# A Mamba-2 block and a Hadamard-rotated FFN on eight cores: counting drained PSUM banks one by one, moving weight splits between two engines, and delaying one load and its statistics

## The chip, the cores and the metric

The kernel runs as one program on the 8 cores of a Trainium2 chip. Cores 0 to 3 are one die, cores 4 to 7 the other. No core waits for another. The time is device microseconds (us) of the slowest core. Engines are named as in the profile: PE is TensorE, DVE is VectorE, ACT is ScalarE, POOL is GpSimd, and SP is SyncE, which issues DMAs.

## The reference

```python
x = L0_attn_u                                  # (1, 2048, 512), float32
x = x + attn(layernorm(x))
x = x + ffn(layernorm(x))

def attn(u):                                   # Mamba-2: 64 heads of 16, state 128, convolution of 4 taps
    z, xBC, dt_raw = split(u @ in_proj_w.T)    # 1024, 1280, 64 columns
    xBC = silu(causal_conv4(xBC) + conv_b)
    xs, B, C = split(xBC)                      # 1024, 128, 128
    dt = softplus(dt_raw + dt_bias);  A = -exp(A_log)
    y = chunked_scan(xs, dt, A, B, C) + xs * D # a recurrence over all earlier tokens
    yg = y * silu(z)
    yn = yg * rsqrt(mean(yg * yg) + 1e-5) * norm_weight
    return yn @ out_proj_w.T

def ffn(x):                                    # fwht is the normalised Walsh-Hadamard transform
    x = fwht(x * SU_ug) / 64
    h = silu((x @ W_gate.T) * s_gate) * ((x @ W_up.T) * s_up)     # 2048 columns
    return ((fwht(h * SU_dp) / 64) @ W_down.T) * s_down
```

## The kernel before

Each core computes 256 output tokens, which it calls its own, and needs the scan's state from all tokens before them. It gets no state from a neighbour: it recomputes the state from 1792 earlier tokens (zeros and a mask stand for tokens that don't exist). The scan phase therefore has an **own stage** (the projection, convolution and local scan of 256 own tokens) and then four **blocks** of earlier tokens, numbered 0 to 3, of 512, 512, 512 and 256 tokens (`SIZES`). Block 0 also carries the scan over the four own chunks. A second phase does the output projection and the FFN.

Precision is held by splitting each float32 operand into a high part in float32r (`xt_hi`, `w_hi`, made by ACT) and a low part (`xt_lo`, `w_lo`, the difference). One projection tile is then 12 matmuls: four slices k of the model dimension, each hi·hi, lo·hi and hi·lo (`products`, L1303 to L1305).

Every block b is a row of ten steps i on PE: `project(b, i)` into one of two PSUM banks `pj`, and behind it whatever is listed for the step. What is listed is written out by hand in tables:

- `NORM_AT` gives the step at which the normalised tokens for block b+1 (called group g = b+2, since group 0 is the own tokens) are transposed on PE, one slice k at a time (`transpose_norm`, L1281). ACT copies the high part (`high_part`), DVE subtracts the low part (`low_part`, L974). For group 3, slices 0 and 3 go to bank `t_ps`, slices 1 and 2 to bank `s_ps`. For group 4 all go to `t_ps`.
- `ROT_SLOTS` gives the steps at which a tile of the down weight is rotated by a Hadamard matmul into `t_ps` (`rotate`, L1297).
- `ROWS_AT` gives the steps at which a sub-block of 128 tokens of the block before is transposed into rows (`rows`, L1399 and L1401, in `s_ps` and `x_ps`). DVE weighs it (`weigh`, L1064) and PE adds it to the state (`add_rows`, L1415).
- `AFTER_SUM` gives the step after which the sums of decays run (`decay_sums`, L1370 and L1372). They need `d_a`, the last result of `finish_dt` on DVE, which is the second half of softplus (L1006 to L1044).

Engines run their instructions strictly in program order and meet by semaphores. DVE's order inside a step of a block is: `finish_dt` if i is 7, then `weigh`, then `low_part`, then the taps of the convolution (`conv`, L989), then `start_dt` if i is 4. The wait of a rotation counts all low parts whose step is not later than its own: `rotate(1, 5)` waits for the low parts of slices 0 and 1 of group 3, though slice 1 went to the other bank. The wait of a transposition counts all slices before it.

In the own stage SP queues the weight tiles in the order they are used and puts the load of the second group of tokens (1 MB, `load_u(1)`) behind the fourth. ACT makes each tile's high part, POOL the low part (`low_weights`, L497), and behind `low_weights(3)` POOL computes the inverse root for the second group (`root(1)`, L486 to L492) from statistics that DVE takes in `norm(1)` (L959 and L964), just ahead of the own tokens' softplus. In block 3 POOL also makes the low parts of the output weights (`low_out`, L612, eight times), whose high parts ACT makes in the same steps (`high_out`, L811). `copy_z` (L747) applies silu to the gate projection and waits until all eight tiles of it are done.

## Time and profile before

| what | value |
|---|---|
| median of 3 runs | 396.81 us (395.58 to 396.9) |
| the profiled execution, its own time | 398.6 us |
| span of its slowest core (core 6), first to last instruction | 396.8 us |
| spans of the eight cores | 390.4 to 396.8 us |
| busy on core 6: PE, DVE, ACT, POOL | 338.6, 262.5, 210.9, 144.7 us |
| mean granted PE clock on core 6 | 0.947 |

All rows further down are of core 6, with times from the start of its span. A row of a timeline reads: start, duration, engine, line of the kernel, operation, tile written <- tiles read, shape, count, and in brackets how long the engine had been idle before it and what released it. Rows of one line and tile that follow each other are merged. The own stage runs to about 60 us, the blocks to about 282 us, the second phase to the end. Granted clock 1.00 is PE's 2.4 GHz, 0.50 is 1.2 GHz.

### The profile page before, as it was taken

To read this page: it belongs to the slowest core of one execution; us is meant where nothing else is said; L and a number is where in the kernel's file an instruction comes from. 1 tells how busy PE (TensorE), PEld (TensorE's weight loads), DVE (VectorE), ACT (ScalarE), POOL (GpSimd) and SP (SyncE) were. 2 spreads that over 40 slices of the span, in tenths; PEclk is the share of its full clock that TensorE was granted. 3 is DMA by queue.
4 is the path that set the end of the run, shared out by engine and by line. 5 is a ranking of instruction groups with operands and counts; after the bars stand their busy time and mean duration, and the time that the engine had idled before them with its cause. 6 is when DMAs were issued, how large, how long until landed. Compare 5 with 4: busy or idle time off the path is not lost. (4 is left out here: it accounts for less than half of the span.)

```text
span 396.8 us, 5838 instructions; the slowest of 8 cores (390.4 to 396.8 us)
## 1 busy us (share of the span) xinstructions
PE 338.6 (85%) x2044; PEld 272.3 (69%) x2044; DVE 262.5 (66%) x451; ACT 210.9 (53%) x388; POOL 144.7 (36%) x180
## 2 busy tenths in 40 slices
PE   0668988998999895989999789955779999999994
PEld 0557876686867673756777567645456599999993
DVE  2489993597979675685689946695566455444424
ACT  1356657972727562368634675364054665566531
POOL 3558231355542311102253206233202257555640
PEclk9979998999999897899999899977989998999999
DMA  7995212000015100001110331070056557454201
GB/s 159 310 312 126 68 24 58 6 7 2 7 32 181 29 0 15 12 2 53 53 55 1 136 144 40 28 212 0 0 171 228 188 212 236 161 161 124 63 0 53
DMA packets 22788, 36.38 MB, mean 92 GB/s; under 512 B 4840, under 2 KB 6120, under 8 KB 22760
## 3 DMA queue, kind: packets, MB, share of 16 engines
q1 hardware_dynamic: 20888, 34.68, 27.2%
q0 software_dynamic: 1872, 1.34, 2.1%
q8 instruction: 16, 0.26, 0.3%
q14 instruction: 12, 0.10, 0.1%
HBM read 31.89 MB, written 4.92 MB: 93 GB/s over the span
## 5 line engine op out<-in xcount | busy, mean ns | idle before, releaser
L1303 PE MATMUL pj<-xt_hi,w_hi 128*128 128x512 f32 (+4 forms) x204 | 83.0, 407 | 9.9 <-ACT even_blocks L695 4.5
L1305 PE MATMUL pj<-xt_hi,w_lo 128*128 128x512 f32 (+4 forms) x204 | 74.4, 365 | 0.0
L1304 PE MATMUL pj<-xt_lo,w_hi 128*128 128x512 f32 (+4 forms) x204 | 74.3, 364 | 0.0
L1303 PEld LDWEIGHTS pj<-xt_hi,w_hi 128*128 128x128 f32 (+1 forms) x204 | 40.6, 199 | 21.4 <-issue 11.8
L989 DVE SCALAR_TENSOR_TENSOR even_blocks<-raw,scan_vectors,even_blocks 128x256 f32<-128x256 f32 (+1 forms) x84 | 51.9, 682 | 2.6 <-ACT even_blocks L717 2.4
L1304 PEld LDWEIGHTS pj<-xt_lo,w_hi 128*128 128x128 f32 (+1 forms) x204 | 40.7, 200 | 8.1 <-issue 3.5
L1305 PEld LDWEIGHTS pj<-xt_hi,w_lo 128*128 128x128 f32 (+1 forms) x204 | 40.4, 198 | 6.2 <-issue 0.4
L716 ACT ACTIVATE raw<-pj 128x512 f32<-128x512 f32 (+1 forms) x36 | 19.6, 544 | 45.1 <-PE pj L1305 45.0
L989 DVE SCALAR_TENSOR_TENSOR odd_blocks<-raw,scan_vectors,odd_blocks 128x512 f32<-128x512 f32 x54 | 41.1, 820 | 0.9 <-ACT odd_blocks L717 0.7
L1996 PE MATMUL gu_ps<-xt_hi,gu_w_hi 128*128 128x256 f32 x128 | 36.6, 286 | 0.9 <-DVE xt_lo L1899 0.9
L512 POOL COPY halo<-raw 128x3 f32<-128x3 f32 x27 | 8.3, 308 | 78.0 <-ACT even_blocks L717 40.4
L1998 PE MATMUL gu_ps<-xt_hi,gu_w_lo 128*128 128x256 f32 x128 | 36.6, 286 | 0.0
L1997 PE MATMUL gu_ps<-xt_lo,gu_w_hi 128*128 128x256 f32 x128 | 36.5, 285 | 0.0
L1727 POOL TENSOR_TENSOR gu_w_lo<-gu_w_raw,gu_w_hi 128x512 fp32r<-128x512 f32 x16 | 21.4, 1342 | 31.4 <-ACT gu_w_hi L1762 30.8
L1064 DVE TENSOR_TENSOR x_weighted<-x_ps,decay_to_end 128x1024 f32<-128x1024 f32 x13 | 15.9, 1222 | 20.0 <-PE x_ps L1401 19.9
L1908 DVE SCALAR_TENSOR_TENSOR z<-gu_ps,ffn_vectors,z 128x256 f32<-128x256 f32 x16 | 7.7, 484 | 31.4 <-ACT z L1817 31.4
L1415 PE MATMUL st_ps<-x_weighted,b_rows 128*128 128x512 f32 x56 | 26.5, 598 | 1.2 <-DVE x_weighted L1064 1.0
L1996 PEld LDWEIGHTS gu_ps<-xt_hi,gu_w_hi 128*128 128x128 f32 x128 | 25.0, 195 | 1.7 <-DVE xt_lo L1899 1.1
L1997 PEld LDWEIGHTS gu_ps<-xt_lo,gu_w_hi 128*128 128x128 f32 x128 | 25.0, 195 | 0.5
L1998 PEld LDWEIGHTS gu_ps<-xt_hi,gu_w_lo 128*128 128x128 f32 x128 | 25.0, 195 | 0.0
L506 POOL COPY raw<-halo 128x3 f32<-128x3 f32 x36 | 15.7, 439 | 21.7 <-DVE odd_blocks L989 15.6
L1733 POOL TENSOR_TENSOR w_lo<-dn_w_raw,w_hi 128x512 fp32r<-128x512 f32 x16 | 21.2, 1324 | 5.0 <-ACT w_hi L1771 5.0
(257 smaller groups left out, 774.3 us busy)
## 6 DMA issues: line engine op xcount, KB each, us to landing
gu_w_raw<-in_w_gate SPq DMA_DIRECT2D x16, 256.0 KB, 3.4
gu_w_raw<-in_w_up SPq DMA_DIRECT2D x16, 256.0 KB, 3.9
dn_w_raw<-rotated_dram SPq DMA_DIRECT2D x16, 256.0 KB, 2.7
u_tiles<-in_u SPq DMA_DIRECT2D x3, 1024.0 KB, 13.9
odd_blocks<-in_w_in SPq DMA_DIRECT2D x10, 256.0 KB, 12.5
rotated<-in_w_down SPq DMA_DIRECT2D x8, 256.0 KB, 2.8
rotated_dram<-rotated SPq DMA_DIRECT2D x8, 256.0 KB, 2.0
u_tiles<-in_w_out SPq DMA_DIRECT2D x2, 1024.0 KB, 7.6
```

The lines of the kernel that those rows point to most:

```text
L716: nc.scalar.activation(raw[:, ci % NSL, HALO:HALO + size], src[:, 0:size], ACT.Copy)
L989: ins = nc.vector.scalar_tensor_tensor(acc, raw[:, ci % NSL, k:k + size], cw[:, t, k:k + 1], acc, ALU.mult, ALU.add)
L1064: nc.vector.tensor_tensor(heads(xw[n % 2]), heads(src[:]), ew[b % 2][:, 1 + s, :].unsqueeze(2).broadcast_to([P, NH, HD]), ALU.mult).then_i ...
L1303: nc.tensor.matmul(dst, hi_w[:, k, 0:m], hi[:, k], start=(k == 0), stop=False)
L1304: nc.tensor.matmul(dst, hi_w[:, k, 0:m], lo[:, k], start=False, stop=False)
L1305: ins = nc.tensor.matmul(dst, lo_w[:, k, 0:m], hi[:, k], start=False, stop=(k == KD - 1))
L1415: ins = nc.tensor.matmul(st_mem[:, h * 512:(h + 1) * 512], b_rows[n % 2][:], xw[n % 2][:, h * 512:(h + 1) * 512], start=(s == 0), stop=(s ...
L1727: nc.gpsimd.tensor_tensor(wgu_lo[:, r, 1], gu_raw[:, e % GU_RAW, 1], r32(wgu_hi[:, r, 1]), ALU.subtract).then_inc(u_lo, 1)
L1733: nc.gpsimd.tensor_tensor(wd_lo[:, n % DRING], dn_raw[:, n % DN_RAW], r32(wd_hi[:, n % DRING]), ALU.subtract)\
L1996: nc.tensor.matmul(dst, wgu_hi[:, r, half, k, :], xh_hi[:, k, :], start=(k == 0), stop=False)
L1997: nc.tensor.matmul(dst, wgu_hi[:, r, half, k, :], xh_lo[:, k, :], start=False, stop=False)
L1998: ins = nc.tensor.matmul(dst, wgu_lo[:, r, half, k, :], xh_hi[:, k, :], start=False, stop=(k == KD - 1))
```

## The change

Five edits, named here as the prediction names them.

- **Low parts by bank.** `rotate` no longer counts the low parts of steps (1, 5) and (1, 7), which are the slices in `s_ps`. `transpose_norm(3, 3)` waits for slice 0 alone, the one that had its bank.
- **Low parts ahead of softplus's end.** `finish_dt` stands behind `low_part` at step (1, 7), moves to step (2, 6) behind `weigh` and ahead of `conv` in block 2, and to step (3, 6) ahead of everything in block 3. The sums of block 2 run after step 8 instead of 9 (`AFTER_SUM`).
- **Output weight splits on DVE.** `low_out` is DVE's, in the last part of the scan phase: two ahead of block 3's first `weigh`, three behind the second, one behind the last `add_state`, two between the last products.
- **Second tokens later.** SP queues `load_u(1)` behind the seventh weight tile, DVE takes `norm(1)` between the second and third pair of own convolution tiles, and POOL runs `root(1)` behind `low_weights(7)`.
- **copy_z.** The gate's silu of pair q waits for 2q+2 tiles instead of all eight.

```diff
-AFTER_DT, AFTER_SUM = 2, (9, 9, 9, 8)
+AFTER_DT, AFTER_SUM = 2, (9, 9, 8, 8)
 ...
-                if p == 3:
+                if p == 6:
                     load_u(1)
 ...
                 low_weights(p)
-                if p == 3:
+                if p == 7:
                     root(1)
 ...
-                    if b == NBK - 1 and i:
-                        low_out(i - 1)
 ...
-                act.wait_ge(z_done, TI)
+                act.wait_ge(z_done, 2 * q + 2)
 ...
-            norm(1)
             dve.wait_ge(o_u, 1)
             start_softplus(w2, w3, w4)
             conv_own(0)
             conv_own(1)
+            norm(1)
             conv_own(2)
 ...
                 for i in range(2, NB + 1):
-                    if i == 7:
+                    if b == NBK - 1 and i == 6:
                         finish_dt(b)
                     if (b, i) in ROWS_AT:
                         weigh(b - 1, ROWS_AT[b, i])
                     if (b, i) in NORM_AT:
                         low_part(b + 2, NORM_AT[b, i])
+                    if (b, i) in ((1, 7), (2, 6)):
+                        finish_dt(b)
 ...
             add_state(b - 1)
+            low_out(0)
+            low_out(1)
             weigh(b, 0)
             weigh(b, 1)
+            low_out(2)
+            low_out(3)
+            low_out(4)
             add_state(b)
+            low_out(5)
             for q in range(TI // 2):
+                if q >= 2:
+                    low_out(4 + q)
 ...
+                elif g == 3 and k == 3:
+                    pe.wait_ge(xt_lo_done, g * KD + 1)
                 elif g:
                     pe.wait_ge(xt_lo_done, g * KD + k)
 ...
-                pe.wait_ge(xt_lo_done, KD * 3 + sum(slot <= (b, i) for slot in NORM_AT))
+                drained = [(slot[0] - 1) * KD + k + 1 for slot, k in NORM_AT.items() if slot <= (b, i) and slot not in ((1, 5), (1, 7))]
+                pe.wait_ge(xt_lo_done, KD * 3 + max(drained))
```

The order of DVE in block 1, steps 6 to 8, before. `xt_lo1<-s_ps` is the low part of slice 2 of group 3, `dt_work` and `d_a` are `finish_dt`.

```order
L1064 TENSOR_TENSOR x_weighted<-x_ps,decay_to_end0 128x1024
L989 SCALAR_TENSOR_TENSOR even_blocks<-raw,scan_vectors,even_blocks 128x512 x6
L1006 TENSOR_SCALAR dt_work2<-dt_work4 128x256
L1008 SCALAR_TENSOR_TENSOR dt_work2<-dt_work2,dt_work4 128x256 x3
L1009 SCALAR_TENSOR_TENSOR dt_work2<-dt_work2,dt_work3 128x256
L1010 TENSOR_SCALAR dt_work4<-dt_work0 128x256
L1011 SCALAR_TENSOR_TENSOR dt_work1<-dt_work2,dt_work4 128x256
L1042 TENSOR_TENSOR dt_work1<-dt_work1,mask 128x256
L1044 TENSOR_TENSOR d_a<-dt_work1,scan_vectors 128x256
L974 TENSOR_TENSOR xt_lo1<-s_ps,xt_hi1 128x512
```

The same place after (line numbers below `low_out` are 8 lower).

```order
L1056 TENSOR_TENSOR x_weighted<-x_ps,decay_to_end0 128x1024
L981 SCALAR_TENSOR_TENSOR even_blocks<-raw,scan_vectors,even_blocks 128x512 x6
L966 TENSOR_TENSOR xt_lo1<-s_ps,xt_hi1 128x512
L998 TENSOR_SCALAR dt_work2<-dt_work4 128x256
L1000 SCALAR_TENSOR_TENSOR dt_work2<-dt_work2,dt_work4 128x256 x3
L1001 SCALAR_TENSOR_TENSOR dt_work2<-dt_work2,dt_work3 128x256
L1002 TENSOR_SCALAR dt_work4<-dt_work0 128x256
L1003 SCALAR_TENSOR_TENSOR dt_work1<-dt_work2,dt_work4 128x256
L1034 TENSOR_TENSOR dt_work1<-dt_work1,mask 128x256
L1036 TENSOR_TENSOR d_a<-dt_work1,scan_vectors 128x256
```

The low part moved ahead of the nine instructions of `finish_dt`.

POOL's order in the own stage before: the weight splits (L497) and the root of the second group (L486 to L492).

```order
L497 TENSOR_TENSOR w_lo<-odd_blocks,w_hi 128x512 x2
L486 TENSOR_SCALAR var_eps<-mean_var 128x4
L490 TENSOR_TENSOR rstd<-var_eps,neg_half 128x4
L491 TENSOR_TENSOR minus_mean_rstd<-mean_var,rstd 128x4
L492 TENSOR_SCALAR minus_mean_rstd<-minus_mean_rstd 128x4
L497 TENSOR_TENSOR w_lo<-odd_blocks,w_hi 128x512 x5
L542 DMA rotated<-in_c_dr 128x4x512
```

And after.

```order
L497 TENSOR_TENSOR w_lo<-odd_blocks,w_hi 128x512 x6
L486 TENSOR_SCALAR var_eps<-mean_var 128x4
L490 TENSOR_TENSOR rstd<-var_eps,neg_half 128x4
L491 TENSOR_TENSOR minus_mean_rstd<-mean_var,rstd 128x4
L492 TENSOR_SCALAR minus_mean_rstd<-minus_mean_rstd 128x4
L497 TENSOR_TENSOR w_lo<-odd_blocks,w_hi 128x512
L542 DMA rotated<-in_c_dr 128x4x512
L497 TENSOR_TENSOR w_lo<-odd_blocks,w_hi 128x512 x2
```

Four splits moved ahead of the root, and three now stand behind it instead of seven.

DVE's order at the end of the scan phase before: L1071 is `add_state`, L1064 `weigh`, L1252 and L1255 the last products and sums of y.

```order
L1071 TENSOR_TENSOR state<-st_ps,state 128x1024
L1064 TENSOR_TENSOR x_weighted<-pj,decay_to_end1 128x1024
L1064 TENSOR_TENSOR x_weighted<-x_ps,decay_to_end1 128x1024
L1071 TENSOR_TENSOR state<-st_ps,state 128x1024
L1252 TENSOR_TENSOR z<-t_ps,z 128x512
L1252 TENSOR_TENSOR z<-s_ps,z 128x512
L1252 TENSOR_TENSOR z<-x_ps,z 128x512
L1255 TENSOR_TENSOR y<-y,z 128x512
```

And after, with the eight splits (L1121, `w_lo<-u_tiles`) between them.

```order
L1063 TENSOR_TENSOR state<-st_ps,state 128x1024
L1121 TENSOR_TENSOR w_lo<-u_tiles,w_hi 128x512 x2
L1056 TENSOR_TENSOR x_weighted<-pj,decay_to_end1 128x1024
L1056 TENSOR_TENSOR x_weighted<-x_ps,decay_to_end1 128x1024
L1121 TENSOR_TENSOR w_lo<-u_tiles,w_hi 128x512 x3
L1063 TENSOR_TENSOR state<-st_ps,state 128x1024
L1121 TENSOR_TENSOR w_lo<-u_tiles,w_hi 128x512
L1260 TENSOR_TENSOR z<-t_ps,z 128x512
L1260 TENSOR_TENSOR z<-s_ps,z 128x512
L1121 TENSOR_TENSOR w_lo<-u_tiles,w_hi 128x512
L1260 TENSOR_TENSOR z<-x_ps,z 128x512
L1263 TENSOR_TENSOR y<-y,z 128x512
```

The first two splits now stand ahead of the first `weigh`, the next three ahead of the last `add_state`, and POOL has none of them.

## Rows read from the trace of the kernel before

**Rows 1.** Whom PE waited for: line, releaser, us in total, times, longest.

```profile
PE pj L1370 <- DVE d_a L1044: 4.8, 2, 4.2
...
PE t_ps L1297 <- DVE xt_lo L974: 4.3, 1, 4.3
...
PE s_ps L1399 <- ACT even_blocks L734: 4.1, 1, 4.1
PE t_ps L1281 <- DVE xt_lo L974: 3.0, 1, 3.0
...
PE s_ps L1399 <- DVE xt_lo L974: 2.0, 1, 2.0
...
PE pj L1303 <- ACT decay_to_end L819: 1.1, 1, 1.1
```

**Rows 2.** Windows: stretch, busy time of each engine, granted PE clock, DMA share, GB/s.

```profile
154.10:160.90 6.80, 6.09 (x12) 4.14 (x13) 0.57 (x1) 0.60 (x1) 0.00 (x0) 0.50 0.10 39
...
327.20:337.90 10.70, 10.70 (x68) 10.08 (x67) 6.14 (x10) 5.91 (x14) 8.15 (x6) 0.81 0.70 221
```

**Rows 3.** Timeline of PE in block 1, steps 6 to 8.

```profile
155.87 1.42 PE L1303 MATMUL pj<-xt_hi,w_hi 128*128 128x512 f32 x1
...
161.40 0.27 PE L1399 MATMUL s_ps<-ident,odd_blocks 128*128 128x128 f32 x1
...
162.30 0.48 PE L1303 MATMUL pj<-xt_hi,w_hi 128*128 128x512 f32 x1
...
165.14 0.59 PE L1415 MATMUL st_ps<-x_weighted,b_rows 128*128 128x512 f32 x1
```

**Rows 4.** Timeline of DVE in block 1, steps 5 to 7.

```profile
153.97 0.69 DVE L974 TENSOR_TENSOR xt_lo<-s_ps,xt_hi 128x512 fp32r<-128x512 f32 x1
162.58 1.23 DVE L1064 TENSOR_TENSOR x_weighted<-x_ps,decay_to_end 128x1024 f32<-128x1024 f32 x1 [7.92 <-PE x_ps L1401]
...
171.44 0.68 DVE L974 TENSOR_TENSOR xt_lo<-s_ps,xt_hi 128x512 fp32r<-128x512 f32 x1
```

**Rows 5.** Timeline of DVE in block 2, the end of `finish_dt`.

```profile
219.36 1.37 DVE L1044 TENSOR_TENSOR d_a<-dt_work,scan_vectors 128x256 f32<-128x256 f32 x1
```

**Rows 6.** Timeline of DVE in block 3, steps 6 to 8.

```profile
256.38 1.23 DVE L1064 TENSOR_TENSOR x_weighted<-x_ps,decay_to_end 128x1024 f32<-128x1024 f32 x1 [3.12 <-PE x_ps L1401]
...
265.23 0.29 DVE L1044 TENSOR_TENSOR d_a<-dt_work,scan_vectors 128x128 f32<-128x128 f32 x1
```

**Rows 7.** Timeline of ACT in block 3, around the sums of decays.

```profile
263.03 1.28 ACT L819 ACT_TABLE_LOAD   x1
...
270.03 0.39 ACT L716 ACTIVATE raw<-pj 128x256 f32<-128x256 f32 x1 [2.33 <-PE pj L1305]
```

**Rows 8.** Timeline of DVE, a weight split alone.

```profile
10.25 0.69 DVE L1128 TENSOR_TENSOR w_lo<-odd_blocks,w_hi 128x512 fp32r<-128x512 f32 x1 [0.47 <-ACT w_hi L667]
```

**Rows 9.** Timeline of DVE at the scan phase's end.

```profile
281.38 1.22 DVE L1071 TENSOR_TENSOR state<-st_ps,state 128x1024 f32<-128x1024 f32 x1 [2.43 <-PE st_ps L1415]
...
286.28 1.35 DVE L1255 TENSOR_TENSOR y<-y,z 128x512 f32<-128x512 f32 x1
```

**Rows 10.** Timeline of POOL at the scan phase's end.

```profile
274.95 1.93 POOL L598 TENSOR_TENSOR state<-state,decay_to_end 128x1024 f32<-128x1024 f32 x1 [2.22 <-DVE state L1071]
```

**Rows 11.** Timeline of POOL in the own stage.

```profile
24.27 0.23 POOL L486 TENSOR_SCALAR var_eps<-mean_var 128x4 f32<-128x4 f32 x1 [4.13 <-DVE mean_var L964]
...
26.21 5.78 POOL L497 TENSOR_TENSOR w_lo<-odd_blocks,w_hi 128x512 fp32r<-128x512 f32 x4
```

**Rows 12.** Timeline of DVE in the own stage.

```profile
21.43 2.47 DVE L959 BATCH_NORM_STATS2 stats<-u_tiles 128x6 f32<-128x512 f32 x4 [1.00 <-DMA u_tiles<-in_u]
```

**Rows 13.** Timeline of ACT in the own stage.

```profile
22.07 0.63 ACT L667 ACTIVATE w_hi<-odd_blocks 128x512 fp32r<-128x512 f32 x1 [3.32 <-DMA odd_blocks<-in_w_in]
```

**Rows 14.** Timeline of ACT at the own stage's end.

```profile
59.85 1.06 ACT L747 ACTIVATE z<-pj 128x512 f32<-128x512 f32 x2
```

**Rows 15.** Timeline of PE where the own projections end.

```profile
42.34 0.60 PE L1281 MATMUL t_ps<-ident,u_tiles 128*128 128x128 f32 x4
```

More of the change, by code:

```diff
@@ L607, in gate @@
                 nc.gpsimd.tensor_tensor(v, v, g, ALU.mult).then_inc(y_gated, 1)
-            def low_out(t):
-                pool.wait_ge(o_hi, t + 1)
-                n = out_slot(t)
-                nc.gpsimd.tensor_tensor(w_lo[:, n].rearrange("p k m -> p (k m)"), o_raw[:, t, :],
-                                        r32(w_hi[:, n]).rearrange("p k m -> p (k m)"), ALU.subtract).then_inc(o_lo, 1)
             head(0, 0)
@@ L1124, in own_state, with low_out @@
                     nc.vector.tensor_tensor(state[:], x_ps[:], state[:], ALU.add).then_inc(state_done, 1)
+            def low_out(t):
+                dve.wait_ge(o_hi, t + 1)
+                n = out_slot(t)
+                nc.vector.tensor_tensor(w_lo[:, n].rearrange("p k m -> p (k m)"), o_raw[:, t, :],
+                                        r32(w_hi[:, n]).rearrange("p k m -> p (k m)"), ALU.subtract).then_inc(o_lo, 1)
             norm(0)
```

## The prediction

> **What bounds the kernel now.** I read the list of PE's waits first, then the granted clock in windows, then the timelines of each engine around the five places that the change touches. PE is the engine that runs nearly through: outside its waits it works without a gap from block 0 to the end of block 3, so a wait of PE inside a block is time of the kernel. The list of waits [rows 1] shows six that the change aims at. Two are for a low part in block 1, 4.26 us at its step 5 (shown as 4.3) and 1.96 us at its step 8 (2.0). One of 2.97 is for a low part in block 2 (3.0), one of 1.06 for the exponentials of block 2's sums (1.1). One of 4.19 is for `d_a` in block 3 (4.8 over two, the longest 4.2), and one of 4.12 is for silu behind it (4.1). The reader is to see next that a wait costs more than itself: from 154.1 to 160.9 us, right behind the longest wait of block 1, PE is granted 0.50 of its clock, and the projection there starts at 155.87 and gives way to the rows at 161.40, 5.53 us, where the next one takes 162.30 to 165.14, 2.84 us [rows 2, 3].
>
> **Low parts by bank and low part ahead, block 1.** The rotation of step 5 waits for a low part that DVE makes only after `start_dt`, ending at 153.97 + 0.69 = 154.66 [rows 4]. With the new count it needs a low part that is long done, and runs at about 150.55. That returns 4.26. The rotation at full clock frees PE 0.5 sooner than at half, and the projection behind it takes 2.84 instead of 5.53, 2.69 less: I count both, as no wait is left ahead of them. What is late next: the rows of step 6 overwrite `s_ps` and still need that low part. PE reaches them at 150.55 + 0.52 + 2.84 = 153.9 and waits until 154.75, 0.84. The wait of 1.96 at step 8 goes: the low part of slice 2 now stands ahead of `finish_dt`, which lies between the end of the convolution and 171.44 [rows 4] and takes 3.8. DVE can bear being pulled ahead: it was idle for 7.92 before the weighing of step 6 [rows 4]. In the new order I get the weighing at 155.8 to 157.0, the convolution to 161.1, the low part at 162.2 against PE's rows at 163.4, `finish_dt` to 166.1 and the next weighing to 167.3 against its use at 167.6. All are in time, by 0.3 at the tightest. Sum for block 1: 4.26 + 0.5 + 2.69 + 1.96 - 0.84 = 8.6 us less. Bounds: 3.4 if the half clock comes anyway and the second wait stays, 9.4 if the rows don't wait.
>
> **Block 2.** The wait of 2.97 is for a low part that stands behind both the convolution of step 6 and `finish_dt`. The new order swaps these two and leaves the low part behind both, so most of the wait stays. What changes: the last instruction of `finish_dt` took 1.37 beside a POOL product [rows 5] where its like alone takes 0.42. POOL reaches that product only after a halo copy which waits for the same convolution, now later, so this 0.9 is saved. The sums move to step 8, where their input is ready, and PE no longer waits for their exponentials: 1.06 [rows 1]. The convolution's last tile comes later on ACT, behind the exponentials and their table, but DVE has 2 us to spare before PE needs the next result. Together 1.9 less, bounds 0 and 4.
>
> **Block 3.** `finish_dt` for 128 columns now runs where DVE was idle for 3.12 [rows 6] ahead of the weighing of step 6. Its nine instructions take 2.8 when POOL's splits don't stretch them, so `d_a` is there at about 256.1 instead of 265.23 + 0.29 = 265.52 [rows 6], and PE's 4.19 wait is gone. What is late next is ACT: the table load for the exponentials ends at 263.03 + 1.28 = 264.31, the exponentials take 0.33, and the evacuation of the last projection, which was at 270.03 [rows 7], starts at 264.6 (the projection itself, at full clock, ends at 264.2). So block 3 gains 5.4, and the 4.12 wait for silu behind it stays whole, since table load and silu follow the evacuation on ACT as before. Bounds: 3 (the projection still at half clock, and a later d_a) and 6.4.
>
> **Splits on DVE in the tail.** One costs 0.69 alone [rows 8], so eight cost 5.5 of DVE. The first two lie ahead of `weigh(3, 0)`, after an `add_state` that now ends about 2.4 us before the rows are ready: 1.4 fits. But POOL's decay of the state starts at the same moment and lasts 1.93 [rows 10], and DVE's instructions with two SBUF operands wait for such a POOL instruction: the last sum but one of y took 1.35 beside POOL [rows 9] against 0.69. So the second split ends some 0.7 late and PE's `add_rows` with it. Three fit into the 2.43 that DVE waits for the last `add_rows` [rows 9], one into the wait for the first product. The last two lie on the path to the last y, beside POOL's sums: about 1.0. The tail costs 1.7. Bounds: 0 (all hidden) and 4.5 (five of them exposed and two stretched).
> The Trainium skill, page "SBUF — State Buffer", section "SBUF: two separate sides", says that DVE and GpSimd take a shared port pair as an exclusive lock for a whole instruction. By that, the worst case of the second split would be POOL's full 1.93 in place of my 0.7, 1.2 more on the sum; the rows agree that the loser waits until the other has ended.
>
> **Second tokens later.** Here I expect a loss. Before, ACT waited 3.32 for a weight tile behind the 1 MB load [rows 13] and DVE 1.00 for that load [rows 12]; both go, and the first own projections start some 2 us sooner. But POOL runs the root between splits, and it waits for statistics: it began at 24.27 [rows 11]. Now the statistics stand behind softplus's start (4.0, beginning at 21.0 instead of 24.1) and twelve taps. The taps take 0.40 each, and the two or three that meet a POOL split 1.0 more (four splits took 5.78 beside DVE [rows 11]). So the statistics begin at 31.7 and end 2.7 later (2.47 of it are [rows 12]), and the root ends at 34.3 + 2.0 = 36.3. The splits 8, 9 and 10 follow at 1.45 each with a DMA issue of 0.87 between: 37.8, 40.1, 41.6. The ninth own projection can't start before 37.9, with PE idle since about 31.3, and a wait that long is followed by half clock elsewhere in this trace [rows 2]. The last three projections then end between 43.1 (full clock, 1.43 each) and 44.4 (half clock for most of it) against 42.34 before [rows 15]. From there PE and ACT run as before. I take 1.5 more, bounds -1.5 (if this stage ends with the earlier start kept) and 4.
>
> **copy_z.** ACT comes to its gate copies at 59.85 without having been idle [rows 14], after the last gate tile is done, so the weaker wait changes nothing: 0.
>
> **Sum.** -8.6 - 1.9 - 5.4 + 1.7 + 1.5 = -12.7 us. The profiled execution took 398.6, so its like would take 385.9. Its own time is 1.8 above the median of 396.81, and the same difference from that gives 384.1 us.
>
> **Rivals.**
> - *The own stage's wait and the clock give back more.* POOL's root behind `norm(1)` costs the full 4 and the tail 4.5, and block 1 keeps half of its half clock (1.3): 384.1 + 2.5 + 2.8 + 1.3 = 390.7. For it: PE idles over 6 us in the new own stage. Against: PE had spare time there before. Anything between, 386.5 to 391: 0.20.
> - *The own stage gains.* If the last three splits don't gate PE, the earlier start is kept and the sum is 3 better: 381.1. For it: four waits of PE there were for ACT and POOL. Against: the order of POOL. 0.12.
> - *The low parts don't free PE.* The rows of step 6 need the same low part as the rotation; if DVE were the bound there, the wait would only move by one step and block 1 gain 0.5 in all, with the rest of the sum 392.2. DVE's idle 7.92 [rows 4] speaks against. 0.03, with what else leaves the time within 0.5%.
> - *Slower: a lower granted clock through the blocks.* In the second phase PE is granted 0.81 while it is busy without a gap [rows 2]. If closing the gaps between 150 and 282 us brought this level there, a projection of 2.84 would take 3.51, 0.235 more for each us of PE's work. The about 117 us of work there would cost 27, and the kernel take about 411. It decides from 54 us at this level (12.7 / 0.235). Against: between 64 and 131 us PE has no wait over 1 us and is granted 1.00 throughout. 0.04.
> The Trainium skill, page "TensorE: Matmul & The Clock Gate", section "What's actually happening", says that a peak-current limit takes a whole die to 13/16 of the clock when three or more of its cores run dense matmuls. By that page this rival should hold wherever all cores are dense; the trace agrees with the level in the second phase and not in block 0.
>
> **How the numbers follow.** The forecast, 382.3 to 386.5 as its own range, gets 0.61. The range of 380.5 to 390.5 us reaches over the gain of the own stage and most of the first rival, and leaves out about 0.15. A change of 0.5%, 2 us, is about what a measurement of this kernel can tell from none. Faster by more than that: 0.93 (forecast, both near rivals). Within it: 0.03. Slower: 0.04.
>
> **What would show each step right or wrong.** Block 1: no PE wait for a low part of 4 us at the rotation, one of under 1 us before the rows of step 6, and no window at 0.50 there. Block 2: a wait of about 2 us for a low part remains, that for the exponentials is gone. Block 3: none for `d_a`, and 4.1 for silu still there. Own stage: one PE wait of 5 to 7 us released by POOL's split, and the own projections ending 0.7 to 2 us later than 42.3. Tail: the last sum of y about 1.7 later against block 3's end. The prediction is wrong as a whole if a window at 0.81 appears before the second phase, or if DVE's convolution taps become what PE waits for in block 1.

## The result and the profile after

| | before | after |
|---|---|---|
| median of 4 runs, us | 396.86 | 385.92 (385.25 to 386.47) |
| ratio, 95% interval | | 0.9724 (0.9687 to 0.9761) |
| profiled execution, own time | 398.6 | 385.25 |
| spans of the eight cores | 390.4 to 396.8 | 378.2 to 383.5 |

The forecast was 384.1 us with its own range of 382.3 to 386.5, the measured median is 1.8 later. To see where the time went I cut each core's trace at the same instructions of PE. The table has the median over the eight cores of each piece, in us.

| piece, by what PE starts | before | after | difference | working |
|---|---|---|---|---|
| own projections | 28.95 | 30.22 | +1.27 | +1.5 with the next line |
| to block 0 | 18.06 | 17.86 | -0.20 | |
| block 0 | 58.78 | 58.77 | 0 | 0 |
| block 1 | 60.24 | 50.59 | -9.65 | -8.6 |
| block 2 | 49.32 | 48.46 | -0.86 | -0.9 |
| block 3 to its first rows | 44.47 | 37.46 | -7.01 | -5.4 and -1.06 |
| rows to the last products | 8.53 | 9.72 | +1.19 | +0.7 |
| products to second phase | 7.91 | 8.96 | +1.05 | +1.0 |
| second phase | 106.60 | 106.82 | +0.22 | 0 |

The list of PE's waits in the changed kernel (core 0, its slowest; columns as in [rows 1]):

```profile
PE pj L1314 <- POOL w_lo L497: 6.6, 1, 6.6
PE dn_ps L1942 <- DVE gated_lo L1855: 5.2, 1, 5.2
PE s_ps L1410 <- ACT even_blocks L726: 4.4, 1, 4.4
...
PE t_ps L1291 <- DVE xt_lo L966: 2.1, 1, 2.1
...
PE s_ps L1410 <- DVE xt_lo L966: 0.6, 1, 0.6
PE pj L1381 <- DVE d_a L1036: 0.5, 1, 0.5
```

The wait of 4.3 at the rotation and that of 2.0 before the rows [rows 1] are replaced by 0.6 in all, the 4.8 for `d_a` by 0.5, the 3.0 in block 2 by 2.1, and the 1.1 for the exponentials is gone. The wait for silu is still there (4.4, was 4.1), and a new one of 6.6 for POOL's split heads the list. That for `gated_lo` at the start of the second phase grew from 4.2 to 5.2: this is where the splits in the tail show. Of `copy_z` nothing shows, as forecast: the piece from the own projections to block 0 takes 18.07 with it and the own stage as before (`e2_noown`, below), and 18.06 without.

Windows of the changed kernel (core 0; columns as in [rows 2]): the stretch of block 1 of [rows 2], the own stage's wait, block 2 behind its wait, and the rows of block 3.

```profile
154.10:160.90 6.80, 6.22 (x32) 4.46 (x31) 5.47 (x9) 2.81 (x5) 0.94 (x4) 1.00 0.00 0
...
35.00:41.80 6.80, 3.02 (x14) 3.02 (x15) 2.60 (x7) 1.53 (x3) 6.53 (x8) 0.50 0.16 25
...
212.50:215.90 3.40, 3.40 (x12) 3.02 (x11) 3.40 (x7) 3.39 (x2) 0.23 (x1) 0.50 0.34 83
...
256.90:263.70 6.80, 5.95 (x21) 4.83 (x22) 6.38 (x7) 1.35 (x4) 2.31 (x1) 0.50 0.00 0
```

Block 1 runs at full clock where [rows 2] had 0.50. On core 0 each wait of 2 us or more that is left is followed by a stretch at half clock (1.2 GHz); on core 6 none follows the 2.0 in block 2. PE in block 1, the place of [rows 3]:

```profile
150.60 1.02 PE L1308 MATMUL t_ps<-rotated,tile_hadamard 128*128 128x512 f32 x2
151.06 0.80 PE L1314 MATMUL pj<-xt_hi,w_hi 128*128 128x512 f32 x1
151.69 0.39 PE L1315 MATMUL pj<-xt_lo,w_hi 128*128 128x512 f32 x1
...
153.97 0.39 PE L1316 MATMUL pj<-xt_hi,w_lo 128*128 128x512 f32 x1
154.94 0.33 PE L1410 MATMUL s_ps<-ident,odd_blocks 128*128 128x128 f32 x1 [0.58 <-DVE xt_lo L966]
```

These times can't be held against the working's, which are core 6's: the two cores come to block 1 at different times, and core 6 had 3.4 us of half clock at its start, which core 0 of the changed kernel doesn't have. Core 4 does:

```profile
134.01 0.76 PE L1511 MATMUL t_ps<-even_blocks,x 128*32 128x64 f32 x20 [1.78 <-issue]
151.20 1.02 PE L1308 MATMUL t_ps<-rotated,tile_hadamard 128*128 128x512 f32 x2
155.54 0.33 PE L1410 MATMUL s_ps<-ident,odd_blocks 128*128 128x128 f32 x1 [0.58 <-DVE xt_lo L966]
```

Counted from the block's first projection, the rotation starts after 31.0 us on core 4 (the working has 31.2), the rows after 35.3 (35.4).

### The profile page after: what moved, and what is told of

It is laid out like the page before. It is cut to its first block and busy times, and to the rows that moved or that the text cites. A ratio compares the mean times of both kernels' runs of the same rounds, so it can differ in the third digit from the quotient of the medians.

```text
span 383.5 us, 5838 instructions; the slowest of 8 cores (378.2 to 383.5 us)
## 1 busy us (share of the span) xinstructions
PE 333.4 (87%) x2044; PEld 269.6 (70%) x2044; DVE 259.2 (68%) x459; ACT 210.8 (55%) x388; POOL 133.6 (35%) x172
## 5 line engine op out<-in xcount | busy, mean ns | idle before, releaser
L1314 PE MATMUL pj<-xt_hi,w_hi 128*128 128x512 f32 (+4 forms) x204 | 81.3, 398 | 11.9 <-POOL w_lo L497 6.6
L1315 PE MATMUL pj<-xt_lo,w_hi 128*128 128x512 f32 (+4 forms) x204 | 73.0, 358 | 0.0
L1316 PE MATMUL pj<-xt_hi,w_lo 128*128 128x512 f32 (+4 forms) x204 | 72.9, 357 | 0.0
L981 DVE SCALAR_TENSOR_TENSOR even_blocks<-raw,scan_vectors,even_blocks 128x256 f32<-128x256 f32 (+1 forms) x84 | 44.4, 592 | 6.1 <-ACT even_blocks L687 5.1
L1315 PEld LDWEIGHTS pj<-xt_lo,w_hi 128*128 128x128 f32 (+1 forms) x204 | 39.9, 196 | 7.7 <-issue 3.4
L1316 PEld LDWEIGHTS pj<-xt_hi,w_lo 128*128 128x128 f32 (+1 forms) x204 | 39.6, 194 | 6.0 <-issue 0.6
L1426 PE MATMUL st_ps<-x_weighted,b_rows 128*128 128x512 f32 x56 | 27.3, 615 | 0.8 <-DVE x_weighted L1056 0.8
L1056 DVE TENSOR_TENSOR x_weighted<-x_ps,decay_to_end 128x1024 f32<-128x1024 f32 x13 | 15.9, 1222 | 10.0 <-PE x_ps L1412 10.0
## 6 DMA issues: line engine op xcount, KB each, us to landing
u_tiles<-in_u SPq DMA_DIRECT2D x3, 1024.0 KB, 11.8
```

Of the source, the lines that this page charges most:

```text
L981: ins = nc.vector.scalar_tensor_tensor(acc, raw[:, ci % NSL, k:k + size], cw[:, t, k:k + 1], acc, ALU.mult, ALU.add)
L1056: nc.vector.tensor_tensor(heads(xw[n % 2]), heads(src[:]), ew[b % 2][:, 1 + s, :].unsqueeze(2).broadcast_to([P, NH, HD]), ALU.mult).then_i ...
L1314: nc.tensor.matmul(dst, hi_w[:, k, 0:m], hi[:, k], start=(k == 0), stop=False)
L1315: nc.tensor.matmul(dst, hi_w[:, k, 0:m], lo[:, k], start=False, stop=False)
L1316: ins = nc.tensor.matmul(dst, lo_w[:, k, 0:m], hi[:, k], start=False, stop=(k == KD - 1))
L1426: ins = nc.tensor.matmul(st_mem[:, h * 512:(h + 1) * 512], b_rows[n % 2][:], xw[n % 2][:, h * 512:(h + 1) * 512], start=(s == 0), stop=(s ...
```

## Experiments

Each of the first four is the kernel before with one edit alone, all on one chip. The ratio is to the kernel before on the same chip, whose median was 398.53 us.

### The low parts by bank alone

```diff
-                pe.wait_ge(xt_lo_done, KD * 3 + sum(slot <= (b, i) for slot in NORM_AT))
+                pe.wait_ge(xt_lo_done, KD * 3 + max(drained))
```

(with the list `drained` and the wait of `transpose_norm(3, 3)` as in the change)

> The kernel before with one edit: the rotations and the last transposition of group 3 count the low parts by bank. Theory of additive edits: block 1 loses the wait of 4.3 us and the half clock behind it, about 7 to 7.7 us less in all (392 falls to a ratio of 0.981), with a wait of 2 us or a little more left for the low part behind finish_dt at step 8, and blocks 2 and 3, the own stage and the tail as in the kernel before. Rival, the clock moves: the half clock shows up behind another gap of block 1, and the gain is the wait alone, 4.3 us less (0.989). Rival, DVE is the bound: the wait comes back at the rows of step 6, under 1 us less.

Measured: 0.9871 (0.9836 to 0.9907), 5.1 us less. The time alone speaks for the rival in which the clock moves (0.989), and the 0.981 of the theory lies outside the interval. The pieces decide. Block 1 took 53.53, 6.7 less; blocks 2 and 3 were 0 and 0.5 shorter, rows to products 0.6 and the second phase 0.5 longer, so a part of the gain is lost elsewhere. The 6.7 meets the working for this edit, 4.26 + 0.5 + 2.69 - 0.84 = 6.6. Both rivals are out: on no core does a half clock follow at another wait of block 1 (four of the cores have one at its start, as four had before), in the window of block 1 (core 0) the clock is 1.00, and the second wait stays at its 2.0. On cores with the half clock at the block's start the edit brings 60.9 - 54.3 = 6.6, on the others 59.5 - 52.7 = 6.8.

```profile
150.00:157.00 7.00, 6.42 (x33) 4.99 (x32) 5.57 (x9) 2.48 (x5) 0.74 (x3) 1.00 0.10 37
```

### Softplus's end alone

```diff
-AFTER_DT, AFTER_SUM = 2, (9, 9, 9, 8)
+AFTER_DT, AFTER_SUM = 2, (9, 9, 8, 8)
-                    if i == 7:
+                    if b == NBK - 1 and i == 6:
                         finish_dt(b)
 ...
+                    if (b, i) in ((1, 7), (2, 6)):
+                        finish_dt(b)
```

> The kernel before with the softplus end moved in blocks 1, 2 and 3 and the sums of block 2 one step sooner, nothing else. Additive edits: block 1 loses 2.0 us, block 2 0.9, block 3 about 5 to 6, since POOL's weight splits still run beside finish_dt in block 3 and stretch it, but it has several us to spare there; 8 to 9 us less in all (ratio about 0.979). Rival, the moves need POOL's splits gone: finish_dt in block 3, stretched to 5 us or more and put ahead of the weighing, makes the weighing and the taps of step 6 late, PE waits for them, and block 3 gains under 3 us, so 5 to 6 us less in all.

Measured: 0.9793 (0.9753 to 0.9833), 8.2 us less. Block 1 was 4.3 shorter instead of 2.0, block 2 2.5 instead of 0.9, block 3 6.3; rows to products took 9.53, 1.0 longer, the second phase 1.1 longer. So POOL's splits did not spoil the early `finish_dt` in block 3. What is over in blocks 1 and 2 is the clock. In block 2 five cores have no half clock any more; the three that keep it take 48.4 to 48.5, 0.9 less. Windows behind the second wait of block 1 in the kernel before, core 0 first, then core 6:

```profile
167.20:170.60 3.40, 3.40 (x14) 3.01 (x13) 2.19 (x3) 1.86 (x3) 0.00 (x0) 0.51 0.02 5
```

```profile
170.20:173.60 3.40, 1.44 (x15) 1.42 (x14) 2.04 (x5) 1.45 (x3) 0.31 (x2) 1.00 0.02 5
```

On cores 0, 1, 4 and 7 of the kernel before a stretch of half clock follows this wait of 2 us, on cores 2, 3, 5 and 6 it doesn't. All my rows were of core 6. With the wait gone, so is this stretch: where it was, block 1 goes from 59.5 to 55.9, 3.6 less, and where it wasn't from 60.9 to 58.5, 2.4 less.

### The splits on DVE alone

```diff
-                    if b == NBK - 1 and i:
-                        low_out(i - 1)
 ...
+            low_out(0)
+            low_out(1)
             weigh(b, 0)
             weigh(b, 1)
+            low_out(2)
 ...
```

> The kernel before with the eight output weight splits on DVE in the tail instead of on POOL in block 3, nothing else. Additive edits: rows of block 3 to the last product 1.2 us later, the last sum of y another 1.0 later, and block 3 itself 1 to 2 us shorter, because finish_dt at step 7, which PE waits for there, is no longer stretched by POOL's splits: 0 to 1 us more in all (ratio 1.000 to 1.003). Rival, the tail's loss is in the clock: the two rows of block 3 run at half clock only because the new order leaves PE idle sooner; then the tail costs 1 us here and the kernel is 1 us faster.

Measured: 0.9981 (0.9962 to 0.9999), 0.8 us less, which is the rival's number and not the theory's. Block 3 was 3.6 shorter, more than either theory had: PE waits 2.4 for `d_a` in place of 4.8, and on most cores the stretch of half clock behind it is 3.4 us long instead of 6.8. The products to the second phase took 8.96, 1.05 more, exactly as in the changed kernel. Rows to products took 8.81, only 0.3 more, though the same two splits stand beside POOL's decay. The second phase was 1.5 longer, with its stretches at 0.81, which vary from run to run.

```profile
PE pj L1376 <- DVE d_a L1036: 2.4, 2, 1.9
```

This edit and the one before aim at the same wait. With `finish_dt` early, block 3 takes 38.12; with the splits moved as well, 37.46. So inside the whole change the splits bring 0.7 and cost 0.3 + 1.05: a loss of 0.7 by the pieces, where alone they are a gain. No run has the whole change without them.

### The second tokens later alone

```diff
-                if p == 3:
+                if p == 6:
                     load_u(1)
 ...
-            norm(1)
             dve.wait_ge(o_u, 1)
 ...
             conv_own(1)
+            norm(1)
             conv_own(2)
```

(and `root(1)` behind the seventh split)

> The kernel before with the later load, statistics and root of the second tokens, nothing else. My theory: one wait of PE of 6 to 7 us for POOL's split at the ninth own projection, projections end 1.3 us later, ratio 1.003. Rival, hidden: the own stage's later part waits for DVE and ACT anyway, and the time is the same within 0.3 us. Rival, the level of 0.81 seen in the changed kernel's own stage belongs to this edit: if it shows up here too on several cores between 22 and 32 us, then it comes from the denser start of the projections (PE without the waits for weight tiles), and not from the edits in the blocks.

Measured: 1.0057 (1.0034 to 1.008), 2.3 us more. The own stage to block 0 is 1.5 longer in the trace, PE's wait for the split is 6.4. The edit is a loss, as forecast, and one above the 1.003 expected. And the level of 0.81 (1.95 GHz) ahead of the second phase came with it, on cores 2, 3, 6 and 7; none of the three other edits alone showed it there. Core 2:

```profile
24.00:31.30 7.30, 3.73 (x24) 3.36 (x24) 7.30 (x18) 4.51 (x11) 0.60 (x1) 0.81 0.92 290
```

The four edits sum to -5.1 - 8.2 - 0.8 + 2.3 = -11.8 us; the whole change measured -10.9.

### Repairs on the changed kernel

The chips of all further runs granted PE 0.81 on some of their cores for 100 us and more in most executions, of the kernel before too (up to 418 us, by the mean clock of its cores), so these runs have no useful interval; I compare pieces of the trace on cores that had no 0.81 in them.

**The own stage undone.**

```diff
-                if p == 7:
+                if p == 3:
                     root(1)
```

(and `load_u(1)`, `norm(1)` back)

> The changed kernel with the second tokens' load, statistics and root put back where they were before. My theory: what the later load costs is the wait for POOL's root, so this is 1.3 to 2.3 us faster than the changed kernel (ratio about 0.968 against 0.972), with no level of 0.81 ahead of the second phase. Rival: the loss was hidden or chance, and the ratio is the changed kernel's own.

Measured on cores 0, 1, 4 and 5: own projections 28.4 and 18.07 to block 0, together 1.6 less than the changed kernel's 48.1. That fits the 1.5 of the edit alone. The times (392.15 for the profiled execution) don't tell. Cores 6 and 7 had 0.81 from 21 us here, so this level is not the edit's alone: other chips show it without.

**POOL's root behind all splits.**

```diff
-                if p == 7:
+                if p == NM - 1:
                     root(1)
 ...
-                if i in (6, 7):
-                    apply(1, 2 * i - 12)
-                    apply(1, 2 * i - 11)
+            for i in range(NORM[1]):
+                apply(1, i)
 ...
-                if i == NM - 1:
-                    transpose_norm(1, 0)
 ...
-                if t in (1, 3, 5):
-                    transpose_norm(1, t // 2 + 1)
+                if t in (1, 2, 3, 5):
+                    transpose_norm(1, (1, 2, 3, 5).index(t))
```

> The changed kernel with the later load kept, but POOL's root of the second tokens behind all ten weight splits, the four normalisations on ACT behind the own tiles' evacuations instead of between them, and the first transposition of the second tokens behind the second gate tile. My theory: the 6.6 us wait of PE for POOL's split goes; the own projections end at about 37.5 to 39 instead of 44.7 and block 0 starts 4 to 6 us sooner, so 4 to 6 us less than the changed kernel (ratio about 0.96). Rival, something else is late: the gate weights or the convolutions behind the statistics on DVE hold PE up in its place, and under 2 us are won. Rival, the clock: with the own stage nearly without a gap the level of 0.81 lasts longer or is seen on all cores, and half of the gain is given back.

Measured: the projections took 23.1 on cores 0 and 1, 7 less, and the next piece 19.4, 1.6 more: block 0 starts 5.6 us sooner on these cores. Cores 4 to 7 had no 0.81 up to there either, and took 42.9 to 46.3 for the two pieces against 48.1, so 1.8 to 5.2 less; over the eight cores of the kernel with all three repairs, below, it is 4.5. POOL (core 0):

```profile
30.31 3.65 POOL L497 TENSOR_TENSOR w_lo<-odd_blocks,w_hi 128x512 fp32r<-128x512 f32 x2 [3.01 <-ACT w_hi L658]
34.29 0.38 POOL L486 TENSOR_SCALAR var_eps<-mean_var 128x4 f32<-128x4 f32 x1 [0.33 <-DVE mean_var L954]
```

The same stretch of POOL in the changed kernel (core 0):

```profile
34.94 0.37 POOL L486 TENSOR_SCALAR var_eps<-mean_var 128x4 f32<-128x4 f32 x1 [7.39 <-DVE mean_var L956]
...
37.26 1.46 POOL L497 TENSOR_TENSOR w_lo<-odd_blocks,w_hi 128x512 fp32r<-128x512 f32 x1
```

POOL sat idle for 7.39 with splits queued behind the waiting root. With the splits first, it starts the root at nearly the same time, 34.3, and PE's list has no wait for a split any more. This is the cause of the 6.6 us wait.

**Two splits back on POOL.**

```diff
             decay_state(NBK - 1)
+            low_out(6)
+            low_out(7)
 ...
             for q in range(TI // 2):
-                if q >= 2:
-                    low_out(4 + q)
```

> The changed kernel with the last two output weight splits on POOL, behind its last decay of the state, where it is idle. My theory: the two splits that stood between DVE's last products go, and the start of the second phase comes 1.0 us sooner; POOL's two splits fall beside DVE's second weighing and its three splits, and stretch these by 1 to 2 us in a place where DVE waits 2 us anyway: 0.5 to 1 us less than the changed kernel (ratio about 0.970). Rival: the contention lands on the weighing that PE waits for, and the kernel is no faster or slower by up to 1 us.

Measured: products to the second phase 8.28, 0.7 less, on all eight cores; rows to products 8.8 to 9.8, as before the repair. The first theory holds, for the larger part. DVE (core 2), its first product and its last sum of y:

```profile
265.66 0.69 DVE L1266 TENSOR_TENSOR z<-t_ps,z 128x512 f32<-128x512 f32 x1 [0.63 <-PE t_ps L1629]
...
270.11 0.69 DVE L1269 TENSOR_TENSOR y<-y,z 128x512 f32<-128x512 f32 x1
```

The same two in the changed kernel (core 0):

```profile
268.77 0.69 DVE L1260 TENSOR_TENSOR z<-t_ps,z 128x512 f32<-128x512 f32 x1 [0.62 <-PE t_ps L1623]
...
274.27 0.69 DVE L1263 TENSOR_TENSOR y<-y,z 128x512 f32<-128x512 f32 x1
```

From the first product to the end of the last sum DVE takes 270.80 - 265.66 = 5.14 us, where the changed kernel takes 274.96 - 268.77 = 6.19. So DVE gets its 1.05 back, and 0.4 of it is lost behind the last sum, before the second phase's first instruction. What that is stays open.

**Block 2 like block 1.**

```diff
-AFTER_DT, AFTER_SUM = 2, (9, 9, 8, 8)
+AFTER_DT, AFTER_SUM = 2, (9, 9, 9, 8)
-                    if (b, i) in ((1, 7), (2, 6)):
+                    if (b, i) in ((1, 7), (2, 7)):
```

> The changed kernel with block 2 built like block 1: finish_dt behind the low part at step 7, and the sums after step 9. My theory: the 2.0 us wait for the low part in block 2 goes, with the half clock behind it where there is one (1.7 us), and the wait for the exponentials of block 2's sums (1.1 us) comes back: 1 to 2.6 us less than the changed kernel (ratio about 0.967). Rival: the wait moves to d_a or to the weighing of step 8, and the time stays.

Measured: block 2 46.05, 2.4 less, block 3 to its rows 38.33, 0.9 more; 1.5 less together. The wait for the low part is gone, and so is the half clock; new are 1.0 for the exponentials and 1.3 for the weighing of step 8 (core 0, waits of PE):

```profile
PE st_ps L1426 <- DVE x_weighted L1056: 2.0, 2, 1.3
...
PE pj L1314 <- ACT decay_to_end L811: 1.0, 1, 1.0
```

**All three.**

> Three repairs together on the changed kernel: POOL's root behind all weight splits with the normalisations and the first transposition moved back, two output weight splits on POOL behind its last decay, and block 2 built like block 1. Theory of additive repairs, from undisturbed cores of the runs before: the stage up to block 0 4.6 us shorter, block 2 and 3 together 1.5, the start of the second phase 0.7; 6.8 us less than the changed kernel, a ratio of about 0.955. Rival: with the gaps gone the level of 0.81 spreads over the blocks on an ordinary chip too, and the kernel is no faster than the changed one.

Measured: one execution of eight had no stretch at 0.81 on any core, 374.92, where four of the eleven of the kernel before on this chip took 395.01 to 396.74. The median span of the cores without 0.81 (told by their mean clock) is 370.6 us against 392.0 of the kernel before, 0.945. By pieces against the changed kernel: to block 0 4.5 less, block 0 1.5 less (on most cores the half clock at its start is gone), block 2 and 3 1.5 less, rows to products 0.6 less, then 0.7 less: about 9, where additive repairs had 6.8. The second phase took 104.97, 1.8 less, and that is no work of the repairs: it had no stretch at 0.81 here, where the changed kernel has 7 to 15 us of one. The medians of all executions are 383.71 and 404.34.

**Sums of block 3 after step 7.**

```diff
-AFTER_DT, AFTER_SUM = 2, (9, 9, 9, 8)
+AFTER_DT, AFTER_SUM = 2, (9, 9, 9, 7)
```

> The three repairs, and the sums of block 3 run one step sooner (after step 7), so that ACT loads the exponentials' table and takes them ahead of the last two evacuations. My theory: PE's wait of 4.4 us for silu at the end of block 3 contains ACT's table load of 1.3 us and exponentials of 0.3 us, which now fall beside projections; an evacuation is late by 1.6 us once, in the place of it: 0.5 to 1.2 us less than with the three repairs alone. Rival: the sums wait for d_a or the late evacuation holds two projections up, and nothing is won.

Measured: block 3 to its rows 38.97, 0.6 more; rows to products 8.90, 0.2 less. The wait for silu shrank from 4.4 to 4.1 only, and one of 1.3 for the exponentials is new, ahead of a projection. Nothing is won, as the rival has it.

**Statistics one pair later.**

```diff
-            norm(1)
             conv_own(2)
+            norm(1)
 ...
-                if t in (1, 2, 3, 5):
-                    transpose_norm(1, (1, 2, 3, 5).index(t))
+                if t in (2, 3, 4, 5):
+                    transpose_norm(1, t - 2)
```

> The three repairs, and DVE's statistics of the second tokens one pair of convolutions later, with their transpositions one gate tile later. My theory: the ninth own tile's evacuation, which waited 2.4 us on ACT for the third pair of convolutions, comes sooner, PE's wait of 1.3 us at the first gate tile goes, and block 0 starts 0.5 to 1.3 us sooner than with the three repairs alone. Rival: the later normalisation or the last transposition holds up block 0 in its place, and it starts no sooner.

Measured: 26.0 for the projections and 17.86 behind them, 43.9 in all against 43.5. No gain: with the wait at the gate tile gone, the same time stands among the projections. It is the rival's outcome, though not at the place that the rival named.

**The three repairs on another chip.**

> The kernel with the three repairs once more, unchanged, for an interval: the first time only one of its executions kept the full granted clock in the second phase on all cores, at 374.9 us, where four of the kernel before had 395.0 to 396.7. My theory: a ratio of 0.945 to 0.950, since every step on undisturbed cores is shorter by the same amounts as alone. Rival: the level of 0.81 in the second phase belongs to this kernel's denser run and shows in most executions on any chip; then most lie near 382 and the ratio is 0.965.

Measured: on this chip five of six executions, and ten of eleven of the kernel before, had cores at 0.81. The one without took 377.72 against 395.14, a ratio of 0.956, between the theory and its rival. The medians of all, 397.41 and 405.35, are 0.980. The span of a core without 0.81 has a median of 371.4 against 391.9, 0.948. So a core without it gains as the theory says, and the slowest core, which sets the time, depends on the granted level. Whether this version meets 0.81 more often than the kernel before (on the chip of the runs ahead seven of eight executions, against seven of eleven) stays open.

This execution shows what the level costs. Windows of core 2 in block 0 and in the second phase, and its timeline inside a projection:

```profile
60.00:120.00 60.00, 60.00 (x454) 46.87 (x453) 43.67 (x62) 34.71 (x60) 25.31 (x30) 0.81 0.02 3
...
289.00:392.00 103.00, 100.10 (x588) 88.58 (x586) 41.86 (x86) 51.60 (x113) 43.29 (x36) 0.81 0.37 123
```

```profile
63.93 0.43 PE L1319 MATMUL pj<-xt_lo,w_hi 128*128 128x512 f32 x1
...
66.56 0.43 PE L1320 MATMUL pj<-xt_hi,w_lo 128*128 128x512 f32 x1
```

Core 1 of the same execution at full clock:

```profile
57.00:117.00 60.00, 57.74 (x481) 44.27 (x480) 49.01 (x71) 37.36 (x66) 27.82 (x32) 1.00 0.13 38
```

From 63.93 to 66.56 ten matmuls start, 0.263 us apart; at full clock in the changed kernel it is (153.97 - 151.69) / 10 = 0.228. That is 1.15 times, not the 1.235 that the clocks alone would give. By pieces core 2 took 14.3 us more than core 1 from the own projections' end to block 3 in some 150 us at this level, and 10.0 more in the 103 us of the second phase: 0.10 for each us of it.

The Trainium skill, page "TensorE: Matmul & The Clock Gate", section "Seeing it yourself", has the peak-current limit take the whole die. Here it took cores 2 and 3 and left core 1, of the same die, at 1.00; in the profiled executions of this study two neighbouring cores went together. The prediction names an earlier section of that page for the same statement.

## Why the prediction was right, and where its steps missed

**The mechanism and most sizes held.** Blocks 1 to 3 were to bring 8.6 + 1.9 + 5.4 = 15.9, and brought 17.5. The losses were to be 3.2 and are 1.1 + 2.2 = 3.3. The working of 12.7 lies between the difference of the two profiled executions (398.6 - 385.25 = 13.35) and that of the medians (10.9). The 1.8 us by which the forecast time is early can't be put on one edit: the profiled execution of the kernel before was 1.8 above its median, that of the changed kernel 0.7 below its own. I took a sum worked out on an execution that was longer than usual and subtracted it whole from the median. That its own half clock made it longer is likely, as the next paragraph shows for block 1, but no trace of a median execution is there to show it. That the time still falls into the range is in part luck: the pieces sum to 14.0 less, the medians to 10.9, and the forecast lies between them.

**Block 1, right, and 0.8 of its 9.65 is not the edits'.** The edit by bank measured 6.7 alone against 6.6. Half clock stood in block 1 of the kernel before in two patterns. Cores 2, 3, 5 and 6 had 3.4 us of it at the block's start, behind a gap of 1.8 us, then 6.8 behind the wait of 4.3, none behind that of 2.0, and took 60.8 to 61.0. Cores 0, 1, 4 and 7 had none at the start, 3.4 behind each of the two waits, and took 59.5 to 59.7. So the two waits had 6.8 us of half clock behind them on every core, and reading core 6 alone cost nothing there. What differs is the stretch at the start. Core 6 before, the gap and the window behind it, then core 0 at the same place of the block:

```profile
133.15 0.71 PE L1500 MATMUL t_ps<-even_blocks,x 128*32 128x64 f32 x33 [1.76 <-issue]
```

```profile
133.60:137.00 3.40, 3.40 (x57) 3.16 (x46) 1.45 (x3) 0.16 (x1) 2.93 (x7) 0.50 0.29 80
```

```profile
130.90:134.30 3.40, 3.40 (x72) 3.01 (x61) 2.27 (x5) 0.89 (x3) 2.99 (x7) 1.00 0.30 80
```

In the changed kernel the gap is still there on all cores (1.78 on core 4, shown above), and only core 4 has the half clock behind it. Its block 1 takes 52.1, that of the others 50.6. Like against like the edits bring 60.9 - 52.1 = 8.8 and 59.5 - 50.6 = 8.9, against 8.6. Why the stretch follows the gap on four cores before and on one after is open; no edit touches the gap.

**Block 2, right.** 0.86 against 0.9, and the wait for the low part that was to remain is 2.1. Its price is more than itself: without it block 2 is 2.4 shorter.

**Block 3, undersized by 0.5.** 7.0 against 5.4 + 1.06. Softplus's end alone brought 6.3 of it, as worked out. The other 0.7 is there only with the splits gone from POOL, and for that block 3's sum had no term. The wait for silu stayed whole, as said.

**The second split beside POOL's decay: size missed, and cause.** The two splits did take long, DVE 3.02 where two alone take 1.4, beside POOL's 2.31 (core 0 of the changed kernel, DVE, then POOL):

```profile
257.32 3.02 DVE L1121 TENSOR_TENSOR w_lo<-u_tiles,w_hi 128x512 fp32r<-128x512 f32 x2
260.26 1.21 DVE L1056 TENSOR_TENSOR x_weighted<-pj,decay_to_end 128x1024 f32<-128x1024 f32 x1
```

```profile
257.48 2.31 POOL L598 TENSOR_TENSOR state<-state,decay_to_end 128x1024 f32<-128x1024 f32 x1 [7.75 <-DVE state L1063]
```

But the weighing waited for them by 0.3 only, which is what the edit alone shows. The other 0.9 of the 1.2 is PE's half clock behind the wait for silu. With softplus's end moved alone, and no split on DVE, the same piece is already 1.0 longer and has the same 6.8 us of half clock in it. In the changed kernel this piece takes 8.81 on cores 5 and 7 and 9.3 to 9.9 on the other six, with the same instructions; on core 5 the window has more clock than on core 0 (0.50, shown above):

```profile
256.00:262.80 6.80, 6.51 (x25) 4.75 (x26) 6.68 (x7) 0.56 (x2) 2.06 (x1) 0.79 0.00 0
```

**The last two splits, right** (1.05 against 1.0), **and the own stage** too: 1.1 to 1.6 by the pieces of three comparisons against 1.5, with one wait of 6.6 for POOL's split and half clock behind it. The time of the edit alone, 2.3 (1.4 to 3.2), allows somewhat more.

**A wrong criterion.** The prediction was to be wrong as a whole if a window at 0.81 appeared before the second phase. It did, on cores 2 to 7 of the changed kernel, in the own stage. Core 2:

```profile
22.70:29.30 6.60, 4.97 (x38) 4.78 (x37) 6.57 (x12) 4.66 (x13) 2.44 (x2) 0.81 0.99 315
```

PE is busy for 4.97 of the 6.60 and waits 6.6 soon after for POOL, so 0.81 should cost next to nothing here; no run has this stage at full clock beside it. A criterion on a clock level has to name the place and the length at which it decides.

**The slower rival, priced too high.** I gave it 0.235 us for each us of PE's work. The rows have 0.15 for each us in a projection and 0.10 for each us of the stretch. The change's 12.7 would have been given back not after 54 us at this level but after some 127. The level through the blocks does exist, on other chips, and by the mean clocks for the kernel before as well: nothing shows it to be an effect of the closed gaps, since on the chips that showed it the kernel before had a low mean clock too (down to 0.822 on a core; there is no trace of it on these chips), and on the first neither the kernel before nor the edits in the blocks had it in their profiled executions. It isn't ruled out either: on the chip of the single edits, softplus's end alone had one execution of six at 410.74 us, with mean clocks of 0.83 to 0.85 on one die, and none of the 17 of the kernel before there came over 399.87.

## What to carry to other kernels

Before an instruction with a wait is moved on an in-order engine, look at what is queued behind it: one root ahead of three splits cost PE 6.6 us, and behind them PE doesn't wait for POOL, and block 0 starts 4.5 us sooner. Price the waits of TensorE with the half clock that may follow them, added up over a whole block and on all cores: the same wait had it on four cores and not on the other four, which had it twice as long behind the wait ahead. And compare cores that have the same stretches, or a stretch that no edit touches is taken for a gain. Two edits that attack the same wait must be priced together: the splits' move gained 0.8 us alone and lost 0.7 by the pieces beside the other.

## What the runs showed of the hardware

- Half clock (1.2 GHz) followed waits of PE of 2 us or more, not always: the 2.0 us wait of block 1 was followed by 3.4 us of it on cores 0, 1, 4 and 7, and a gap of 1.8 us at the block's start on the four others. The stretches inside the blocks of these traces last 3.4, 6.8 or 10.2 us.
- At 0.81 a 512-column matmul of a projection starts every 0.263 us, at full clock every 0.228: 1.15 times.
- 0.81 came and went by pairs of neighbouring cores, for 4 to 161 us, on three chips in most executions; in the profiled executions of the change and of the four single edits never in the blocks.
